# Scores of a pair of heads by three products over the whole TensorE array, keys on a block diagonal

### Which function is being tuned?

```python
def _L1_attn_ref(x, Wq, Wk, Wv, Wo):        # x: [8, 576, 64], normalised
    H, KD = (8, 64)
    b, s, c = x.shape
    q = jnp.einsum('bsc,oc->bso', x, Wq).reshape(b, s, H, KD).transpose(0, 2, 1, 3)
    k = jnp.einsum('bsc,oc->bos', x, Wk)
    v = jnp.einsum('bsc,oc->bos', x, Wv).reshape(b, s, KD)
    scores = jnp.einsum('bhsd,bdt->bhst', q, k) / np.sqrt(8.0)
    attn = jax.nn.softmax(scores, axis=-1)
    ctx = jnp.einsum('bhst,btd->bhsd', attn, v)
    ctx = ctx.transpose(0, 2, 1, 3).reshape(b, H * KD, s)
    return jnp.einsum('bcp,oc->bop', ctx, Wo).transpose(0, 2, 1)
```

### Which lines change?

Instead of four products for the scores of a step (one or two for each half of the array's rows, and one over all rows for the last 64 keys of both heads), there are three products over all 128 rows. The keys are laid out in 1152 columns: head 0's keys have zeros in rows 64 to 127, head 1's in rows 0 to 63. The zeros are written once, by a memset at the stage's start; the keys of each image are copied into both places, each by a copy of 64 rows.

```diff
-        keys = sb("keys", [128, 2, 512]); last_keys = sb("last_keys", [128, 2, 128]); q = sb("q", [128, 2, 4, T])
+        keys = sb("keys", [128, 2, ROW]); q = sb("q", [128, 2, 4, T])
...
-            nc.gpsimd.memset(last_keys[:], 0.0).then_inc(s_init, 1)
+            nc.gpsimd.memset(keys[:], 0.0).then_inc(s_init, 1)
...
-                nc.vector.tensor_copy(keys[:, k, :].rearrange("p (j o) -> p j o", j=8), src[:, 0:8, :])
                 for h in range(2):
                     half = slice(64 * h, 64 * h + 64)
-                    i = nc.vector.tensor_copy(last_keys[half, k, half], src[half, 8, :])
+                    nc.vector.tensor_copy(keys[half, k, 640 * h:640 * h + 512].rearrange("p (j o) -> p j o", j=8), src[half, 0:8, :])
+                    i = nc.vector.tensor_copy(keys[half, k, 512 + 64 * h:576 + 64 * h], src[half, 8, :])
...
-                x0 = {0: START[f % 2], 1: START[f % 2] + 640}
-
-                def part(h, x, y):
-                    half = slice(64 * h, 64 * h + 64)
-                    mm(wide[0:r, x:y], q[half, k, hp, t0:t1], keys[half, k, x - x0[h]:y - x0[h]], start=True, stop=True, tile_position=(64 * h, 0))
-
-                a, c = list(span(f, 0, 512)), list(span(f, 640, ROW))
-                if f % 2 == 0:
-                    part(0, *a[0])
-                    part(1, *c[0])
-                    shared_bank_free(f)
-                    part(1, *c[1])
-                else:
-                    part(0, *a[1])
-                    part(1, *c[0])
-                    shared_bank_free(f)
-                    part(0, *a[0])
-                x = START[f % 2] + 512
-                mm(wide[0:r, x:x + 128], q[:, k, hp, t0:t1], last_keys[:, k, :], start=True, stop=True).then_inc(s_full, 1)
+                x0 = START[f % 2]
+                pieces = list(span(f, 0, ROW))
+                if f % 2:
+                    pieces = pieces[1:] + pieces[:1]
+                for at, (x, y) in enumerate(pieces):
+                    if at == 2:
+                        shared_bank_free(f)
+                    i = mm(wide[0:r, x:y], q[:, k, hp, t0:t1], keys[:, k, x - x0:y - x0], start=True, stop=True)
+                i.then_inc(s_full, 1)
```

### What did one profiled run look like?

One profiled execution on the slowest core, in us unless ns is written; L12 is line 12 of the kernel. 1 busy time (PEld: TensorE's weight loads), 2 busy tenths in 40 slices (PEclk: granted clock), 3 DMA queues, 4 the chain that ended last, 5 costly groups with the idle time before them and its releaser, 6 DMA issues. The chain is left out here.

```text
span 6719.8 us, 215700 instructions
## 1 busy us (share of the span) xinstructions
PE 6366.9 (95%) x88016; PEld 4269.9 (64%) x88016; DVE 5600.5 (83%) x7372; ACT 5249.8 (78%) x5103; POOL 334.8 (5%) x379
## 2 busy tenths in 40 slices
PE   8869999999999999999999999999999977999978
PEld 7746666666666666666666666666666644556545
DVE  3369999999999999999999999999999955555545
ACT  2259998998999899989989998999899845555531
POOL 0011111000000000000000000000000000000000
PEclk8879999999999999999999999999999978999978
DMA  2011110110111011101101110111011000000010
GB/s 67 30 39 38 41 35 25 39 41 24 36 41 40 24 36 41 36 25 38 42 27 32 39 40 25 35 41 38 24 38 42 25 4 4 15 29 22 22 33 7
DMA packets 111132, 215.25 MB, mean 32 GB/s; under 512 B 19815, under 2 KB 32658, under 8 KB 109652
## 3 DMA queue, kind: packets, MB, share of 16 engines
q1 hardware_dynamic: 106320, 188.41, 9.2%
q0 software_dynamic: 576, 9.44, 0.4%
q10 hardware_dynamic: 3278, 3.44, 0.2%
HBM read 175.18 MB, written 21.36 MB: 29 GB/s over the span
## 5 line engine op out<-in xcount | busy, mean ns | idle before, releaser
L1369 PE MATMUL l_score<-l_unit,l_sel 128*32 128x288 f32 x67584 | 4302.7, 409 | 67.8 <-DVE l_unit L1085 35.8
L1216 ACT ACTIVATE l_unit<-l_q,l_xdup 128x2304 f32<-128x2304 f32 x1920 | 4118.3, 2209 | 106.0 <-PE l_score L1369 70.2
L1369 PEld LDWEIGHTS l_score<-l_unit,l_sel 128*32 128x32 f32 x67584 | 2801.1, 109 | 1421.2 <-issue 347.3
L1085 DVE TENSOR_SCALAR l_unit<-l_q,l_xdup 128x2304 f32<-128x2304 f32 x2304 | 3235.3, 1412 | 58.7 <-PE l_score L1369 55.8
L1127 DVE SCALAR_TENSOR_TENSOR l_wide_acc<-l_row,l_minus_k,l_wide_acc 128x576 f32<-128x576 f32 x1512 | 1220.2, 810 | 0.0
L2213 DVE TENSOR_REDUCE mq_mx<-mq_wide 128x1 f32<-128x576 f32 (+1 forms) x320 | 240.4, 751 | 238.3 <-PE mq_wide L2382 238.2
L949 POOL TENSOR_TENSOR l_vbs<-l_vb,l_bvb 128x64 f32<-128x64 f32 x288 | 222.1, 772 | 3659.1 <-PE l_score L1393 3520.5
L1240 ACT ACTIVATE l_e<-l_e,l_vb 128x576 f32<-128x576 f32 x288 | 223.0, 774 | 182.0 <-DVE l_e L1138 167.9
L2303 ACT ACTIVATE mq_p<-mq_wide,mq_nmx 128x576 f32<-128x576 f32 (+1 forms) x320 | 234.0, 735 | 119.0 <-DVE mq_nmx L2215 119.0
L1248 ACT COPY l_at<-l_turn 128x512 f32<-128x512 f32 x288 | 166.7, 579 | 166.4 <-PE l_score L1393 145.5
L1168 DVE COPY l_at<-l_score 64x128 f32<-64x128 f32 x288 | 80.3, 279 | 164.0 <-PE l_score L1393 145.5
(11 more groups left out here) (374 smaller groups left out, 4345.5 us busy)
## 6 DMA issues: line engine op xcount, KB each, us to landing
l_row<-q_scratch SPq DMA_DIRECT2D x512, 288.0 KB
q_scratch<-l_signed_q SPq DMA_DIRECT2D x72, 144.0 KB, 4.1
fno_w_modes<-in_f_modes POOLq DMA_DIRECT2D x4, 2304.0 KB, 9.6
mq_cr<-ctx_scratch SPq DMA_DIRECT2D x8, 1152.0 KB, 5.3
ctx_scratch<-mq_c_out SPq DMA_DIRECT2D x8, 1024.0 KB, 4.3
fno_lhs<-fno_spec SPq DMA_DIRECT2D x32, 72.0 KB, 2.2
fno_lhs<-fno_spec ACTq DMA_DIRECT2D x32, 72.0 KB, 2.3
ctx_scratch<-mq_c_out SPq DMA_DIRECT2D x8, 128.0 KB, 4.3
```

The source lines that it names most:

```text
L1085: nc.vector.tensor_scalar(unit[:, (KEYS * p + g) % RING, :, :].rearrange("p a t -> p (a t)"), q[:].rearrange("p a t -> p (a t)"), xdup[:, ...
L1216: nc.scalar.activation(unit[:, (KEYS * p + g) % RING, :, :].rearrange("p a t -> p (a t)"), q[:].rearrange("p a t -> p (a t)"), ACT.Relu, b ...
L1369: last = mm(score[32 * j:32 * j + 32, 2 * (p % 3) + half, 0:288], sel[:, j, 15 - g:47 - g], unit[:, (KEYS * p + g) % RING, j, 288 * half:2 ...
```

### What were the times without the change?

| | before |
|---|---|
| median of 3 runs | 6721.71 us (6716.73 to 6721.86) |
| profiled execution, its own time | 6721.51 us |
| its span in the trace | 6719.8 us |
| granted TensorE clock, mean over the span | 0.967 of full speed |
| TensorE matmuls busy, of the span | 6366.9 us, 95% |
| VectorE, ScalarE busy, of the span | 5600.5 us, 83%; 5249.8 us, 78% |
| the score products L2368, 960 records | 199.9 us, 488 ns each |
| the score products L2382, 320 records | median 323 ns each
| first and last score product start | 5720.1 and 6455.6 us |

### What happened to the run time?

Run time went up by 0.85%.

| | before | after |
|---|---|---|
| median of 6 runs | 6720.92 us (6716.73 to 6723.09) | 6777.7 us (6769.9 to 6781.35) |
| ratio, with its 95% interval | | 1.0085 (1.0075 to 1.0095) |
| profiled execution, its own time | 6721.51 us | 6779.77 us |
| its span in the trace | 6719.8 us | 6778.1 us |
| first to last score step, start to start | 734.6 us | 794.2 us |

The kernel became 56.8 us slower. The two profiled executions differ by 58.3 us, and between the first score step and the last they differ by 59.5: the change costs its time in its own stage.

What follows compares the result with a forecast made beforehand. TensorE was taken to bound the multi-query stage. From 6721.7 us, 120 for longer steps less 33 for waits plus 2 for key copies adds 89, giving 6811 us; predicted 6810 us, range 6780 to 6838.

Steps and rivals of the forecast that it cites:

- TensorE sets the pace, so longer products are paid in full: Mid multi-query stage: TensorE's matmuls busy 354.21 of 360 us, so stage time is its work plus few waits.
- A step without a wait becomes about 0.75 us longer, 2.15 us in place of 1.39: Score steps of the multi-query stage: priced from a projection of 1152 columns; 160 x 0.75 = 120 us more.
- The waits for the shared bank come back, 33 us: Score steps waiting for the shared bank: longer products ahead outlast the wait, so 33.4 us of waits go.
- Some tenths of a microsecond for the copies of the keys by halves, 2 us in all: Before each image's first scores, eight times: key copies by halves add some tenths of a microsecond; 2 us, an estimate.
- The other side: Multi-query stage: halves hardly overlap, scores-maximum-exponential-shared-bank ring holds it; longer products free, waits go, about 6690 us; chance of faster 0.03.

### Why was the prediction right in direction and missed the size?

The main cause of the 56.8 us is that the products of the two heads no longer run beside each other in the two row halves of the array, in a stage in which TensorE is full. With the change's key layout kept and only the old products put back, the kernel took 6722.2 us, the same as before (ratio 0.9999, 0.999 to 1.0009). With the old products and old layout, but both heads in the same row half, it took 6825.95 us, 104.8 us more than before. The Trainium skill, "TensorEngine Tiling (Array Packing)", section Key Properties, says that different tiles of the array work in parallel; the traces agree: the three half products of a step took 1.05 us in two halves and 1.92 us in one.

**TensorE sets the pace, so longer products are paid in full: right.** After the change its matmuls were busy 357.68 of 360 us in the middle of the stage, while VectorE was busy 193.26. Between the first and the last score step the two traces differ by 59.5 us.

**A step without a wait becomes about 0.75 us longer, 2.15 us in place of 1.39: this is the step that failed.** The mechanism held; the size was off. Over the 154 steps from the sixth on, a step without a wait went from 1.43 to 2.01 us on average, 0.58 longer and not 0.75, so about 0.17 x 160 = 27 us were priced too much. Most of it is the new step: the 2.15 us came from a projection that also passes 1152 columns over the whole array, and 0.14 x 160 = 22 us were too much by it. The number of products is not the reason: cut into four products like the projection, the step took 1.95 us and the kernel 6779.98 (6777.7 with three). By its single records the projection loses 0.09 to 0.10 us at its end, where the shape of the work changes to that of the 64-token chunk, and 0.11 at a product of 64 columns, which the score step does not have. That a change of shape has such a price is shown apart from it: in the chunks of 128 tokens three products took 1.94 us with no change beside them, 2.03 to 2.04 with one and, with the products put on 64 rows, 2.13 with two. The 64-column product was not tried by itself. The rest of the 27 us is the other end of the difference, read from one row of 1.39 us.

**The waits for the shared bank come back, 33 us: right that most go, but twice too large.** The 33.4 us summed idle time of TensorE's weight loads, 62 times, and much of that passes while products still run. Of the 62, 30 (11.7 us) belong to the steps of the second of the five chunks, which took 1.43 us all the same. Only 17 steps, those of the third chunk behind the products with the last values (16.5 us of the sum), were longer for it, 2.10 us against 1.48 where that chunk did not wait: 10.6 us in all, and these now take 2.03. Steps behind a projection wait for the copies of queries, keys or values and were not in the sum; they lost 10.2 us before and 4.2 after. Together 16.6 us came back. This error of 17 us had the other sign and hid part of the one above: with the waits at their true size the sum would have been further off, so that the miss was no larger is luck.

**Left out: the whole-array products enter more cheaply.** Behind other whole-array work the scores now start 0.09 us earlier, in 14 steps 0.05, which gives 8 us back in 92 entries. The Trainium skill, "TensorEngine Tiling (Array Packing)", section Key Properties, says that a change of the tiling mode drains TensorE. The traces fit that: at such a change the weight load and the first matmul start together, and without it the load starts 0.11 us ahead, during the work before.

**Some tenths of a microsecond for the copies of the keys by halves, 2 us in all: too small where they show, hidden in the whole.** With the new copies and the old products, the seven steps that wait for these copies took 0.61 us more each, 4.3 us, though the kernel's time was 1 us above before, inside an interval of 6 us to either side. In the changed kernel the longer products in front cover more of the wait (2.19 and 3.35 us in place of 2.55 and 3.71).

Together: 89 predicted (120 for the steps, less 33 for the waits, plus 2 for the copies), less 27 for the steps and 8 for the entries, plus 17 for the waits, less the 2 for the copies (counted with the waits), is 69 us, against 59.5 between the first and last score step. Of the 9 or 10 that remain, about 7 are the first five steps: the sum charged them 0.58 us each, and they became 4.2 us shorter, in a stretch (5706 to 5740 us) whose mean granted clock was 0.70 of full speed before and 0.88 after, between the levels of 1.2 and 2.4 GHz (0.50 and 1.00), behind the idle stretches of TensorE at the start of the stage (4.8 us before its first product). Whether the change has a hand in that is not shown. 1.2 us lie in the work between the steps. **The other side** (the halves hardly overlap, a ring through maximum and exponential holds the stage, 6690 us) is refuted by the 104.8 us above.

So the change traded two things: putting both heads' columns in one row of work costs about 105 us, and dropping the changes between half and whole rows, with the fourth product, gives 48 back (6825.95 to 6777.7). In the traces, behind the fifth step, that is 43.9 us. Three products over 64 rows in place of 128, which bring the changes of shape back, cost 27.9 of them; the rest, 16 us, is more than the 2.9 that a fourth whole-array product cost in the same stretch, and was not taken apart.

### What carries over to other kernels?

Two products with at most 64 rows each that run beside each other are not to be joined by padding with zeros: the padded product streams the columns of both one after the other, and where TensorE is full that is paid in full (a step without a wait went from 1.43 to 2.01 us). A change between half and whole rows has a price of its own, here 0.28 us for a pair of changes around three products (0.09 at the entry, 0.48 in place of 0.39 us, and 0.19 in the step, 2.13 in place of 1.94), so work of one shape is best put side by side. Price a new group of products by a row whose neighbours have the same shape as the group's neighbours will have, and by the mean of the rows that it replaces, not by one of them. Do not take the idle time of the weight loads for time that TensorE loses: of 33.4 us of such waits, 10.6 lengthened a step.

### What did the runs show of the hardware that was not expected?

A contraction over 64 rows was not cheaper than one over 128: with one change of shape around them, three products with the same 1152 columns took 2.04 us on 64 rows and 2.03 to 2.04 on 128. Where the step changed the shape at both ends it was dearer, 2.13 us against 1.94, and the kernel took 6812.05 us against 6777.7. Of the difference between the two traces 27.9 us lie behind the fifth step, at the full granted clock (1.00) in both. The shape in a record does not tell alone where such a price is paid: in the kernel after the change the last transpose ahead of some steps reads 128*64 (at 6120.75), and the weights of the scores behind it are still loaded 0.11 us ahead of their matmul. Cutting 1152 whole-array columns into four products in place of three cost 0.01 us a step (1.95 against 1.94), although each float32 product brings two more weight loads; the loads pass while the products run. All four pieces had 128 columns or more; the projection's piece of 64 columns came with 0.11 us of delay.
